# GpSimd's 256 indirect gathers of expert outputs written out straight, with slot numbers read in place

## The edit

The 32-tile order of the gathers, their waits on the summed tiles and on the stored groups, and the shapes stay. The loop over tiles 8 to 23 and its register arithmetic become straight code, the buffer `tok_idx` goes, and with it the 8 copies of 4 tiles' slot numbers and the waits for them; each indirect DMA reads its 128 slot numbers from `pos_u` itself.

```diff
-        tok_idx = sb("tok_idx", [P, 2, YR, TOPK], U32)
...
-            def slots_of(n, par):
-                pool.tensor_copy(tok_idx[:, par], pos_u[:, bass.ds(n, YR), :]).then_inc(s["idx_cp"], 1)
-            def gather(n, b, par, r):
-                if not isinstance(n, int) or n >= YR:
-                    wait_apart(pool, s["ys_ok"], n - YR + 1)
-                if isinstance(n, int) and n == 2:
+            def gather(n):
+                r, b = n % YR, n // TB
+                wait(pool, s["ys_ok"], n - YR + 1)
+                if n == 2:
                     pool.wait_ge(s["wr_ok"], B)
                     pool.wait_ge(s["po_ok"], B)
-                if r % TB == 0:
-                    late = isinstance(b, int) and b >= SEALED
+                if n % TB == 0:
                     for k in range(2):
-                        wait_apart(pool, sty[k], 8 * NGRP if late else 8 * SEQ_BLK // GB * b + 8 * (E + SEQ_BLK) // GB)
+                        pool.wait_ge(sty[k], 8 * NGRP if b >= SEALED else 8 * SEQ_BLK // GB * b + 8 * (E + SEQ_BLK) // GB)
                 for k in range(TOPK):
                     pool.indirect_dma_start(yg[:, r, k, :], None, block_y,
-                                            bass.IndirectOffsetOnAxis(ap=tok_idx[:, par, r, k:k + 1], axis=0)).then_inc(gat[r], 16)
-            def gathers(q, par, last):
-                for r in range(YR):
-                    gather(YR * q + r, YR // TB * q + r // TB, par, r)
-                    if r == YR - 1 and not last:
-                        slots_of(YR * q + YR, 1 - par)
-                if not last:
-                    wait_apart(pool, s["idx_cp"], q + 2)
-            slots_of(0, 0)
-            pool.wait_ge(s["idx_cp"], 1)
-            gathers(0, 0, False)
-            gathers(1, 1, False)
-            with pool.Fori(1, NT // YR // 2 - 1) as i:
-                for par in range(2):
-                    gathers(2 * i + par, par, False)
-            gathers(NT // YR - 2, 0, False)
-            gathers(NT // YR - 1, 1, True)
+                                            bass.IndirectOffsetOnAxis(ap=pos_u[:, n, k:k + 1], axis=0)
+                                            ).then_inc(gat[r], 16)
+            for n in range(NT):
+                gather(n)
```

More of the change, by code:

```diff
@@ L258, in build @@
                 w_cp wa_cp xt2_ps xt2_ok g_ps h_ok y_ps y_ok
-                idx_cp sh_ps hs_ok sho_ps shared_ok yw_ok y4_ok y2_ok ys_ok acc_ok""".split():
+                sh_ps hs_ok sho_ps shared_ok yw_ok y4_ok y2_ok ys_ok acc_ok""".split():
             s[name] = sem(name)
```

## The program it belongs to

```python
x = x + attention(layernorm(x))                      # 16 heads of 64
h = layernorm(x)
probs = sigmoid(h @ router_w.T + expert_bias)
top_w, top_idx = top_k(probs, 8)
top_w = 2.5 * top_w / (sum(top_w) + 1e-9)
combine[t, top_idx] = top_w
h1 = silu(einsum('th,eih->eti', h, w_gate))
routed = einsum('eti,ehi->th', h1 * combine.T[:, :, None], w_down)
shared = silu(h @ w_gate_shared.T) @ w_down_shared.T
x = x + routed + shared
```

## The kernel as it stood

| what | value |
|---|---|
| median of three runs | 1054.97 us (1054.75 to 1058.98) |
| profiled execution | 1059.32 us, span 1057.5 us |
| busy: PE / DVE / ACT / POOL | 81% / 70% / 73% / 67% of the span |
| GpSimd's gathers | x256, 251.4 us busy, mean 982 ns, from 714.55 to 1050.5 us |
| their idle time | 106.9 us, of it "issue" 77.3 us and one wait of 24.1 us ahead of the first |
| GpSimd's copies of slot numbers | x8, about 0.2 us each |
| TensorE | idle from 968.2 us on |

### Profiler output for the unedited kernel

One profiled execution on the slowest core, in us unless ns is written; L12 is line 12 of the kernel. 1 busy time (PEld: TensorE's weight loads), 2 busy tenths in 40 slices (PEclk: granted clock), 3 DMA queues, 4 the chain that ended last, 5 costly groups with the idle time before them and its releaser, 6 DMA issues.

```text
span 1057.5 us, 30672 instructions
## 1 busy us (share of the span) xinstructions
PE 859.1 (81%) x8800; PEld 665.0 (63%) x8800; DVE 738.6 (70%) x2510; ACT 767.0 (73%) x2405; POOL 708.4 (67%) x892
## 2 busy tenths in 40 slices
PE   5999999999999999999999997888786676553000
PEld 4777777777777777777777775666565455342000
DVE  3558888888878888888888887865576545553323
ACT  4888888888888888888888887579987775553000
POOL 2234776777677677687677677607777777777775
PEclk9999999999999999999999999899998887777555
DMA  7805654444444231231131225778887676664221
GB/s 250 363 7 233 251 202 173 157 190 183 168 174 160 93 109 62 67 109 64 65 112 62 71 95 192 242 258 271 259 264 244 196 223 194 182 182 138 57 57 50
DMA packets 75561, 169.99 MB, mean 161 GB/s; under 512 B 13808, under 2 KB 23984, under 8 KB 75504
## 3 DMA queue, kind: packets, MB, share of 16 engines
q1 hardware_dynamic: 56816, 133.63, 36.0%
q0 software_dynamic: 16384, 33.59, 10.9%
q10 hardware_dynamic: 2304, 2.10, 0.6%
HBM read 66.50 MB, written 102.76 MB: 160 GB/s over the span
## 4 chain that ended last, share of the span: by engine, by line
PE 62%; POOL 13%; issue 7%; DMA 7%; DVE 5%; ACT 3%; ACTq 1%; DVEq 0%; POOLq 0%; SPq 0%
PE psS L433 13%; POOL yg L949 13%; PE psO L508 12%; PE psT L458 10%; PE psY L424 9%; DMA block_y<-y_b 6%; PE psVM L424 5%; PE psA L470 5%; PE psS L619 2%; PE psT L607 1%; ACT y_b L784 1%; ACT w_b L791 1%; DMA yg<-block_y,tok_idx 1%; DVE yg L1326 1%; PE psVM L543 1%
## 5 line engine op out<-in xcount | busy, mean ns | idle before, releaser
L949 POOL DMA_INDIRECT yg<-block_y,tok_idx x256 | 251.4, 982 | 106.9 <-issue 77.3
L921 POOL DMA_INDIRECT slot_x<-xn_src,slot_u x240 | 244.8, 1020 | 97.6 <-issue 53.6
L730 ACT ACTIVATE p_sb<-psS,negmax 128x256 f32<-128x256 f32 x512 | 235.5, 472 | 95.2 <-DVE negmax L1278 94.2
L883 POOL TENSOR_SCALAR p_sb<-p_sb,rinv 128x256 f32<-128x256 f32 x256 | 141.5, 561 | 114.8 <-DVE rinv L1227 110.6
L1278 DVE TENSOR_REDUCE negmax<-psS 128x2 f32<-128x512 f32 x256 | 164.0, 682 | 31.1 <-PE psS L433 30.9
L433 PE MATMUL psS<-qk_sb 64*128 64x256 f32 x1024 | 146.8, 405 | 2.0 <-ACT p_sb L730 2.0
L306 ACT COPY pT_sb<-psT 128x512 f32<-128x512 f32 x256 | 140.6, 616 | 1.4 <-PE psT L458 1.4
L508 PE MATMUL psO<-pT_sb,v_sb 128*64 128x256 f32 x1024 | 138.8, 391 | 3.0 <-issue 0.9
L1319 DVE COPY w_b<-w_all 128x192 f32 x497 | 103.9, 274 | 45.0 <-PE psVM L630 18.6
L458 PE MATMUL psT<-ident,p_sb 128*128 128x128 f32 x1024 | 132.7, 272 | 0.0
L619 PE MATMUL psS<-xbT,w_b 128*64 128x64 f32 x1664 | 77.5, 240 | 66.2 <-DVE w_b L1319 43.9
(11 more groups left out here) (172 smaller groups left out, 1881.3 us busy)
## 6 DMA issues: line engine op xcount, KB each, us to landing
block_y<-zero SPq DMA_DIRECT2D x26, 1024.0 KB
xb<-slot_x SPq DMA_DIRECT2D x104, 256.0 KB
block_y<-y_b SPq DMA_DIRECT2D x104, 256.0 KB
slot_x<-zero SPq DMA_DIRECT2D x15, 1024.0 KB, 4.1
w_all<-in_wgd_dram SPq DMA_DIRECT2D x16, 960.0 KB
slot_x<-zero SPq DMA_DIRECT2D x1, 11264.0 KB, 42.3
yg<-block_y,tok_idx POOLq DMA_INDIRECT x256
slot_x<-xn_src,slot_u POOLq DMA_INDIRECT x240
```

The source lines that it names most:

```text
L730: act.activation(p_sb[:, (g - 1) % 2, h, qt, :], psS[:, h, qt * SEQ:(qt + 1) * SEQ], ACT.Exp, bias=negmax[:, (g - 1) % 2, h, qt:qt + 1], s ...
L883: pool.tensor_scalar(pq, pq, rinv[:, (g - 2) % 2, k // 2, k % 2:k % 2 + 1], 1.0, ALU.mult, ALU.mult).then_inc(s["pn_ok"], 1)
L921: pool.indirect_dma_start(slot_x, bass.IndirectOffsetOnAxis(ap=slot_u[:, int(last), i, j:j + 1], axis=0), (xn2 if last else xn2_src)[:, i, ...
L949: pool.indirect_dma_start(yg[:, r, k, :], None, block_y, bass.IndirectOffsetOnAxis(ap=tok_idx[:, par, r, k:k + 1], axis=0)).then_inc(gat[r ...
```

## Measured

The edit saved 0.75% of the run time.

The changed kernel takes 1049.08 us against 1056.37 us for the kernel before (medians of ten runs each on the same chip); the ratio is 0.9925, 95% interval 0.9911 to 0.994, so about 7.9 us less. With the whole change timed a second time it was 1047.01 us against 1056.91 us, ratio 0.9911 (0.9883 to 0.9938). The median of the kernel before, 1054.97 us in its first three runs, came out 1.4 us higher with more of them.

What follows compares the result with a forecast made beforehand. GpSimd's gathers were taken to bound the last third. 1054.97 us less 6.8 us at the boundaries plus 1.2 us for a stall gave 1049.4 us; predicted 1049.3 us, between 1045.0 and 1054.5 us.

Steps and rivals of the forecast that it cites:

- GpSimd's row of 256 gathers sets the end: Last third, from 714.55 us: GpSimd's gathers, 318 of 336 us with their issue, are the limit; time saved there shortens the end.
- VectorE's shorter waits for gathers: Between the expert groups: VectorE's waits for gathers get a little shorter, changing nothing at the end, which GpSimd sets.
- The size of what goes at the boundaries: Boundaries of four tiles: 5.2 us of idle time over the usual gap at five, plus 1.6 us for seven copies: 6.8 us.
- Why it stood there: Behind the copies at five boundaries: idle 1.00 to 1.64 us where registers are set and the loop turns or is left.
- One more stall of the sequencer of 1.22 us in the straight code: 16 tiles written out: one stall of 1.22 us seen in the 16 already straight, so one more, adding 1.2 us.
- the way to a slower kernel: Straight code runs dry: a stall for each of 16 tiles, 19.5 against 6.8 us, 1067.7 us; slower by over 0.5%: chance 0.05.
- That reading slot numbers from the larger array costs the same: Gathers reading the larger array: same cost expected, as a gather takes one column of 128 either way.
- That the long gathers stay: GpSimd's row: gathers that ran longer, about 10 us in all, should stay.

## Review

### Why the prediction was right, and where its terms were off

The forecast was faster, at 1049.3 us, and the kernel takes 1049.08 us. The way was right, the gain was forecast too small: 5.6 us where the two comparisons give 7.9 and 9.4 us (ratios 0.9925 and 0.9911). That the time was hit so closely is partly luck: the first median of the kernel before was 1.4 us low, and 1.2 us had been taken off the gain by a misreading.

**That GpSimd's row of 256 gathers sets the end: right.** From the start of its first gather to the end of its last, the row became 8.7 us shorter in the first pair of traces, and nothing behind it changed: from the end of the last gather to the end of the span it is 7.0 us in both. VectorE's shorter waits for gathers were forecast to change nothing at the end, and that held too, though what stands ahead of it moved more than "a little": TensorE's last matmul ended 9.7 us earlier, at 952.5 us instead of 962.2 us. GpSimd then still had more than 64 gathers ahead of it in either kernel. That the gathers pace TensorE by way of VectorE fits this, but no run tests it.

**The size of what goes at the boundaries: right, 6.8 us forecast.** A boundary is the place after every fourth tile, where the kernel before copies the slot numbers of the next four. The seven copies add up to 1.7 us in the trace and not to the 1.6 us of the forecast, which makes 6.9 us. Between the gathers the row lost 6.7 us in the first pair of traces and 7.2 us in the mean of two pairs.

**Why it stood there: half right, and here lies the main cause of the outcome.** The prediction blamed registers being set and the loop turning. Neither costs anything that the trace shows without a wait for a copy. With the loop and its register waits on sums and stores kept and only the copies of slot numbers and the waits for them gone (tiles 16 to 23 then gather other rows, as many and as long), no gap is over 0.31 us and the kernel takes 1048.33 us, as fast as the whole change within the uncertainty. With loop, registers and copies all kept, and each copy only issued eight gathers earlier, the gaps with a copy in them fall from 1.2 to 1.9 us to 0.4 to 0.6 us and the time is 1049.61 us. With straight code and the copies in their old place the boundaries are 0.50 to 0.59 us, and the time is 1052.78 us because the gathers themselves took longer there. What cost a microsecond at each of five boundaries was the two together: a wait for a copy just issued holds GpSimd's sequencer until the engine has caught up, and what the sequencer does behind that wait then runs with the engine empty. In the first trace of the kernel before, this idle time comes to 5.2 us over the usual gaps, the larger part of what the row lost between the gathers; the copies themselves are 1.7 us. At tile 12, where registers are set but no loop turns, GpSimd's timeline of the kernel before has 1.34 us of idle time:

```profile
839.80 0.21 POOL L934 COPY tok_idx<-pos_u 128x32 uint32 x1
841.36 0.97 POOL L949 DMA_INDIRECT yg<-block_y,tok_idx  x1 [1.34 <-issue]
```

At tile 16, where the loop also turns, it is 1.64 us, and at tile 24, behind the loop, 1.00 us. No run separates setting registers, turning and fetching code from each other. Without the wait the sequencer is far ahead. At the end of the kernel before it had reached its closing drain while 12 gathers were still to start, as the instructions of that line show (count, duration in ns, start):

```profile
L83 POOLq DRAIN  x1: 20257/20257/20257, 1035.5 to 1035.5; - x1
```

**One more stall of the sequencer of 1.22 us in the straight code: wrong.** The prediction took a piece of 1.22 us on the sequencer, in the chain of waits that ended last, for a stall, and expected one more in the 16 tiles written out. It was the head of that drain. The engine went on at its usual pace beneath it, as GpSimd's timeline of the kernel before shows:

```profile
1034.55 0.94 POOL L949 DMA_INDIRECT yg<-block_y,tok_idx  x1 [0.30 <-issue]
1035.80 0.94 POOL L949 DMA_INDIRECT yg<-block_y,tok_idx  x1 [0.30 <-issue]
1037.04 0.95 POOL L949 DMA_INDIRECT yg<-block_y,tok_idx  x1 [0.30 <-issue]
```

The same piece stands in the chain after, once, and no gap of the 16 tiles written out is over 0.31 us. The 1.2 us taken off the gain for it were a misreading, and so was the base of the way to a slower kernel, one such stall a tile and 1067.7 us.

**That reading slot numbers from the larger array costs the same: right.** The usual gather takes 0.94 to 0.95 us in both kernels.

**That the long gathers stay: not what was measured, and the cause is in part open.** The 256 gathers took 251.4 and 251.9 us before, 249.4 and 248.6 us after, 2.7 us less in the mean. A gather that begins while VectorE's multiplication of 128 x 1024 runs (1.22 us) is held, and ends 0.8 us after the multiplication does: it takes up to 2.00 us instead of 0.94. In all eight traces every gather over 1.1 us long began inside such a multiplication, 0.04 to 0.91 us behind its start. With one copy more ahead of each of seven late tiles of the changed kernel, their second gather moved from 0.14 to 0.27 us before the multiplication's start to 0.03 to 0.17 us behind it. It then took 1.9 to 2.0 us in six of them, and the kernel took 1056.83 us. In the kernel before, a gather behind the copy for tile 24 takes 1.99 us in one trace and 1.23 us in the other. In the first 24 tiles the combines stand between VectorE's other work, and which gathers are held there differs from kernel to kernel and from trace to trace. Two of the other kernels, with copies, took 253.8 and 251.9 us, one without 249.5 us. But the kernel with the seven late copies has none ahead of tile 25, and its gathers up to there took some 3 us more than those of the same code in the changed kernel's own traces. So a difference of 2.7 us can come without any copy, and how much of it is the copies' doing is not settled.

The Trainium skill (page "SBUF — State Buffer", section "Who interferes with whom") says that a VectorE instruction with two SBUF inputs contends with a GpSimd instruction that reads SBUF, and, of VectorE's modes that use two ports, that the one that issues first has the shared ports for the whole instruction while the other is blocked. For a gather that comes second the traces agree with both: the factors of the multiplication lie in SBUF, the gather reads its slot numbers there, and the longest to be held took 2.00 us. For a multiplication that comes second they do not agree with the blocking: begun 0.05 us or more behind the start of a gather, it took its usual 1.2 us, as in the last tile of the kernel before.

```profile
1042.04 0.94 POOL L949 DMA_INDIRECT yg<-block_y,tok_idx  x1 [0.30 <-issue]
1042.16 1.23 DVE L1326 TENSOR_TENSOR yg<-yg,wE_res 128x1024 f32<-128x1024 f32 x1 [6.79 <-DMA yg<-block_y,tok_idx]
```

### What to carry to other kernels

A wait for the instruction that the same engine was given last is cheap when straight code follows it (0.27 us of idle time here, with one exception of 1.02 us) and dear when register instructions or a loop's turn follow (1.0 to 1.6 us): issue the instruction some steps earlier, or do without it, before unrolling a loop. A piece on the sequencer in the chain of waits is a stall only if the engine's own timeline has a hole there. Where a row of short instructions bounds the kernel, look at how the long ones among them stand to the other engine's large operations: here a shift of 0.3 us lengthened the gathers of seven tiles by 5.8 us.

### What the runs showed of the hardware

At the end of the row GpSimd's sequencer was about 15 us ahead of its engine. Where it did not wait for a copy just issued, a loop's turn and one to three waits on registers to a tile cost nothing that the trace shows (gaps of 0.30 to 0.31 us). An indirect gather took over 1.1 us only when it began inside the multiplication of 128 x 1024. Those that began less than 0.25 us ahead of it, or up to 0.03 us behind its start, kept their 0.94 to 0.97 us; of three that began 0.04 us behind it two took 0.94 us and one 2.00 us. Where the gather began from 0.02 us ahead to 0.04 us behind and was not held, the multiplication took 1.23 to 1.30 us, elsewhere 1.20 to 1.23 us. Of the eleven boundaries with copies in straight code, ten took 0.49 to 0.59 us and one 1.45 us, of which 1.02 us idle, where the other trace of the same kernel has 0.58 us; what held it is open.
